# Cross-channel attention: ten of sixteen batches turned by VectorE, in a five-stage order

## What was changed

For ten batches (5 to 8 and 10 to 15, `on_vector`) both inputs are loaded from HBM a second time, in pairs, in 1 KB pieces laid out so that four 32x32-block transposes of 128x512 on VectorE give `xt` and `gt`; TensorE's 16 transposes and the two engines' copies out of PSUM go for these batches. Half of these loads are issued by ScalarE's queue. The low parts (`x_lo`, `g_lo`) move from VectorE to GpSimd. `xt` and `gt` get two slots, raw inputs six, outputs eight (four and two before). The order has five stages: in step i batch i is turned, `gram` runs for i-1, `uv` and scores for i-2, softmax, `y` and `t` for i-3, the last product for i-4. Stores are issued seven steps behind. The loops are unrolled, and the end has an order of its own, in which the second half of the last batch is computed, copied and stored as two quarters. 36 warm-up matmuls stand at the start (24 before).

```diff
-SLOTS = 4
-OUT_SLOTS = 2
+QUAD = 32
+RAW_SLOTS = 6
+SPLIT_SLOTS = 3
+OUT_SLOTS = 8
+STORE_LAG = 7
+PAIRS = 3
-WARM = 24
+WARM = 36
+VECTOR_GROUPS = ((5, 6), (7, 8), (10, 11), (12, 13), (14, 15))
...
+        xz = sb("xz", [P, PAIRS, 2, N])
+        gz = sb("gz", [P, PAIRS, 2, N])
...
+        x_turn = x.rearrange("b (a k) (q m) -> q k (b a) m", a=QUADS, q=QUADS)
+        g_turn = ctx.rearrange("b (a k) (q m) -> q k (b a) m", a=QUADS, q=QUADS)
+        def load_turned(eng, src, dst, loaded, pair, quads):
+            first, count = VECTOR_GROUPS[pair][0], len(VECTOR_GROUPS[pair])
+            for q in quads:
+                into = dst[q * QUAD:(q + 1) * QUAD, pair % PAIRS, 0:count, :]
+                eng.dma_start(into.rearrange("p e (a m) -> p (e a) m", a=QUADS),
+                              src[q][:, QUADS * first:QUADS * (first + count), :]).then_inc(loaded[pair % PAIRS], 16)
...
+        first_steps = (2, 4, 6)
+        issued_in = {first_steps[group] if group < PAIRS else VECTOR_GROUPS[group - PAIRS][-1] + 1: group
+                     for group in range(len(VECTOR_GROUPS))}
...
         @block.gpsimd
...
+            for b in range(B):
+                raw_slot, slot = b % RAW_SLOTS, b % SPLIT_SLOTS
+                if b >= SPLIT_SLOTS:
+                    pool.wait_ge(half_done, 2 * (b - SPLIT_SLOTS) + 2)
+                pool.wait_ge(x_hi_ready, b + 1)
+                nc.gpsimd.tensor_tensor(x_lo[:, slot, :], x_raw[:, raw_slot, :], x_hi[:, slot, :].bitcast(F32),
+                                        ALU.subtract).then_inc(x_lo_ready, 1)
+                pool.wait_ge(g_hi_ready, b + 1)
+                nc.gpsimd.tensor_tensor(g_lo[:, slot, :], g_raw[:, raw_slot, :], g_hi[:, slot, :].bitcast(F32),
+                                        ALU.subtract).then_inc(g_lo_ready, 1)
...
         @block.sync
...
+            for i in range(2, B):
+                for b in range(5, B):
+                    if i == max(2, b - 1 if b in on_vector else b - 3):
+                        if b >= RAW_SLOTS:
+                            sp.wait_ge(x_lo_ready, b - RAW_SLOTS + 1)
+                            sp.wait_ge(g_lo_ready, b - RAW_SLOTS + 1)
+                        load_plain(b)
+                group = issued_in.get(i)
+                if group is not None:
+                    if group >= PAIRS:
+                        pair_turned(sp, group - PAIRS)
+                    load_turned(sp, x_turn, xz, xz_loaded, group, (0, 1))
+                    load_turned(sp, g_turn, gz, gz_loaded, group, (0, 1))
+                if i >= STORE_LAG:
+                    store(i - STORE_LAG)
+            for b in range(B - STORE_LAG, B - 1):
+                store(b)
+            last_slot = (B - 1) % OUT_SLOTS
+            sp.wait_ge(half_copied, 2 * B - 1)
...
         @block.tensor
...
+            def last_quarter(cols, ps):
+                b = B - 1
+                slot = b % SPLIT_SLOTS
+                parts = [(t_hi, 0, x_hi), (t_hi, 1, g_hi), (t_hi, 0, x_lo), (t_hi, 1, g_lo), (t_lo, 0, x_hi), (t_lo, 1, g_hi)]
+                for n, (w, which, moving) in enumerate(parts):
+                    last = nc.tensor.matmul(ps, w[:, b % 2, which, :], moving[:, slot, cols], start=(n == 0),
+                                            stop=(n == len(parts) - 1))
+                last.then_inc(quarter_done, 1)
...
+            for i in range(2, B + 1):
+                g, s, y, l = i - 1, i - 2, i - 3, i - 4
+                if l >= 0:
+                    last_product(l, 0)
+                    if l != B - 4:
+                        last_product(l, 1)
+                    uv_product(s)
+                if i in on_tensor:
+                    turn_half(i, 0)
+                if s >= 0 and l < 0:
+                    uv_product(s)
+                if y >= 0 and i not in on_tensor:
+                    y_product(y)
+                if g >= 0:
+                    gram_half(g, 0)
+                if y >= 0 and i in on_tensor:
+                    y_product(y)
+                if i in on_tensor:
+                    turn_half(i, 1)
+                if y >= 0:
+                    t_product(y)
+                if g >= 0:
+                    gram_half(g, 1)
+                if s >= 0:
+                    s_product(s, s_ps)
+            last_product(B - 4, 1)
+            uv_product(B - 1)
+            last_product(B - 3, 0, 0, 3)
+            y_product(B - 2)
+            pe.wait_ge(xt_copied, 2 * len(on_tensor))
+            s_product(B - 1, last_s_ps)
+            last_product(B - 3, 0, 3, 6)
+            t_product(B - 2)
+            last_product(B - 3, 1)
+            last_product(B - 2, 0, 0, 3)
+            y_product(B - 1)
+            last_product(B - 2, 0, 3, 6)
+            t_product(B - 1)
+            last_product(B - 2, 1)
+            last_product(B - 1, 0)
+            pe.wait_ge(half_copied, 2 * B - 2)
+            last_quarter(third, out_ps[:, third])
+            pe.wait_ge(gt_ready, 2 * on_tensor[-1] + 2)
+            last_quarter(fourth, gt_ps[:, 0:HALF // 2])
...
         @block.scalar
...
+            for i in range(B + 1):
+                s, y, l = i - 2, i - 3, i - 4
+                group = issued_in.get(i)
+                if s >= 0:
+                    gram_high(s)
+                if y >= 0:
+                    exponents(y)
+                if s >= 0:
+                    split_hi(s, x_raw, x_loaded, x_hi, x_hi_ready)
+                if group is not None:
+                    if group >= PAIRS:
+                        pair_turned(act, group - PAIRS)
+                    load_turned(act, x_turn, xz, xz_loaded, group, (2, 3))
+                if l >= 0:
+                    evacuate(l, 0)
+                if l >= 0 and l != B - 4:
+                    evacuate(l, 1)
+                if group is not None:
+                    load_turned(act, g_turn, gz, gz_loaded, group, (2,))
+                if s >= 0:
+                    copy_uv(s)
+                if i in on_tensor:
+                    copy_xt(i, 0)
+                if group is not None:
+                    load_turned(act, g_turn, gz, gz_loaded, group, (3,))
+                if s >= 0:
+                    split_hi(s, g_raw, g_loaded, g_hi, g_hi_ready)
+                if i in on_tensor:
+                    copy_xt(i, 1)
+                if y >= 0:
+                    t_high(y)
+                if i == 1:
...
         @block.vector
...
+            def turn_half(b, half, src, loaded, dst, turned):
+                pair = [b in group for group in VECTOR_GROUPS].index(True)
+                at = VECTOR_GROUPS[pair].index(b)
+                dve.wait_ge(loaded[pair % PAIRS], 64 * (pair // PAIRS) + 64)
+                dve.wait_ge(gram_done, b - 1)
+                blocks = src[:, pair % PAIRS, at, :].rearrange("p (a j i) -> p j a i", a=QUADS, i=QUAD)
+                first = half * TILES // 2
                 cols = slice(half * HALF, (half + 1) * HALF)
+                nc.vector.transpose(dst[:, b % 2, cols].rearrange("p (j a k) -> p j a k", a=QUADS, k=QUAD),
+                                    blocks[:, first:first + TILES // 2, :, :]).then_inc(turned, 1)
...
+            def normalise(y):
+                dve.wait_ge(exp_done, 2 * y + 2)
+                nc.vector.reciprocal(row_inv[:, :], row_sum[:, :]).then_inc(inv_done, 1)
+                dve.wait_ge(inv_done, y + 1)
+                nc.vector.tensor_tensor(probs[:, :, :], probs[:, :, :],
+                                        row_inv[:, :].unsqueeze(2).to_broadcast([P, 2, P]),
+                                        ALU.mult).then_inc(probs_ready, 1)
...
+            for i in range(B + 1):
+                g, y = i - 2, i - 3
+                if y >= 0:
+                    mask_scores(y, s_ps)
...
+                if g >= 0:
+                    gram_low(g)
+                if i in on_vector:
+                    turn_half(i, 0, xz, xz_loaded, xt, xt_turned)
+                if y >= 0:
+                    normalise(y)
+                if i in on_vector:
+                    turn_half(i, 0, gz, gz_loaded, gt, gt_ready)
+                    turn_half(i, 1, xz, xz_loaded, xt, xt_turned)
+                if i in on_tensor:
+                    copy_gt(i, 0)
+                if y >= 0:
+                    copy_y(y)
+                if i in on_vector:
+                    turn_half(i, 1, gz, gz_loaded, gt, gt_ready)
+                if y >= 0:
+                    sum_t(y)
+                if i in on_tensor:
+                    copy_gt(i, 1)
+                if y >= 0:
+                    t_low(y)
+            gram_low(B - 1)
+            mask_scores(B - 2, s_ps)
+            normalise(B - 2)
+            copy_y(B - 2)
+            mask_scores(B - 1, last_s_ps)
+            sum_t(B - 2)
+            normalise(B - 1)
+            t_low(B - 2)
```

(179 more changed lines are left out.)

337 lines of the change are left out of this document (112 added, 225 removed).

## The program it belongs to

```
rgb, geo = x, ctx with the last two axes swapped          # (16, 1024, 128)
heads(x, w) = (x @ w.T).reshape(b, n, 8, d).transpose(0, 2, 1, 3)
xca(q, k, v):
    attn = softmax(einsum('bhni,bhnj->bhij', q, k) * d**-0.5, axis=-1)
    return einsum('bhnd,bhde->bhne', v, attn), heads merged
res_p2r = xca(heads(rgb, wq_rgb),   heads(geo, wk_point), heads(geo, wv_point)) @ proj_p2r.T
res_r2p = xca(heads(geo, wq_point), heads(rgb, wk_rgb),   heads(rgb, wv_rgb))   @ proj_r2p.T
out = (rgb + res_p2r).T + (geo + res_r2p).T               # (16, 128, 1024)
```

## Where the time went without the edit

| what | value |
|---|---|
| time, median of 3 | 145.25 us |
| profiled execution, span | 144.7 us |
| PE busy (share of the span) | 135.4 us (94%) |
| PEld busy | 123.4 us (85%) |
| DVE busy | 99.1 us (68%) |
| ACT busy | 92.6 us (64%) |
| POOL busy | 2.0 us (1%) |
| DMA moved | 25.80 MB, mean 178 GB/s; queue 1's packets 52.2% of 16 engines' span |

### Profiler output for the unedited kernel

How to read it: one execution, slowest core, us unless ns; L and a number is a source line. 1 busy time by engine, 2 the same in 40 slices (tenths; PEclk the granted TensorE clock), 3 DMA queues, 4 the chain that set the end, 5 groups by cost and what they waited for, 6 DMA issues and landing times. The chain is left out here.

```text
span 144.7 us, 3130 instructions
## 1 busy us (share of the span) xinstructions
PE 135.4 (94%) x968; PEld 123.4 (85%) x968; DVE 99.1 (68%) x245; ACT 92.6 (64%) x207; POOL 2.0 (1%) x11
## 2 busy tenths in 40 slices
PE   7599889999999999999999999999999999997871
PEld 7399778999999998999999998989999998986560
DVE  0125797678686977777786878777785969777740
ACT  3125948675766767785876767686867677582821
POOL 5000000000000000000000000000000000000000
PEclk9959999999999999999999999999999999999998
DMA  4999243431919467482828475583927730303033
GB/s 132 246 418 417 96 140 150 147 147 31 348 61 248 191 183 249 142 289 60 296 86 263 172 239 196 165 270 89 310 53 245 317 147 0 145 0 150 2 147 145
DMA packets 7642, 25.80 MB, mean 178 GB/s; under 512 B 849, under 2 KB 977, under 8 KB 7633
## 3 DMA queue, kind: packets, MB, share of 16 engines
q1 hardware_dynamic: 7632, 25.69, 52.2%
HBM read 17.30 MB, written 8.39 MB: 178 GB/s over the span
## 5 line engine op out<-in xcount | busy, mean ns | idle before, releaser
L383 DVE COPY gt<-gt_ps 128x512 f32<-128x512 f32 x32 | 22.1, 691 | 18.1 <-PE gt_ps L228 18.1
L238 PE MATMUL gu_ps<-gt,xt 128*128 128x128 f32 x256 | 34.5, 281 | 0.0
L238 PEld LDWEIGHTS gu_ps<-gt,xt 128*128 128x128 f32 x256 | 33.2, 198 | 1.2
L372 ACT COPY out_sb<-out_ps 128x512 f32<-128x512 f32 x32 | 17.7, 587 | 18.0 <-DMA out_dram<-out_sb 11.0
L387 DVE TENSOR_TENSOR x_lo<-x_raw,x_hi 128x1024 fp32r<-128x1024 f32 x16 | 19.6, 1226 | 4.1 <-ACT x_hi L327 4.1
L318 ACT COPY xt<-xt_ps 128x512 f32<-128x512 f32 x32 | 18.9, 589 | 5.0 <-PE xt_ps L228 4.9
L354 ACT ACTIVATE expd<-scores,min_neg 128x128 f32<-128x128 f32 x32 | 12.6, 395 | 12.8 <-DVE min_neg L427 12.8
L228 PE MATMUL xt_ps<-ident,x_raw 128*128 128x128 f32 x128 | 19.3, 273 | 1.1 <-DMA x_raw<-in_x_dram 1.1
L228 PE MATMUL gt_ps<-ident,g_raw 128*128 128x128 f32 x128 | 19.8, 278 | 0.6 <-DMA g_raw<-in_ctx_dram 0.6
L387 DVE TENSOR_TENSOR g_lo<-g_raw,g_hi 128x1024 fp32r<-128x1024 f32 x16 | 19.5, 1216 | 0.0
L228 PEld LDWEIGHTS xt_ps<-ident,x_raw 128*128 128x128 f32 x128 | 15.4, 142 | 3.2 <-DMA x_raw<-in_x_dram 1.3
(11 more groups left out here) (51 smaller groups left out, 193.1 us busy)
## 6 DMA issues: line engine op xcount, KB each, us to landing
x_raw<-in_x_dram SPq DMA_DIRECT2D x15, 512.0 KB, 3.5
g_raw<-in_ctx_dram SPq DMA_DIRECT2D x15, 512.0 KB, 5.3
out_dram<-out_sb SPq DMA_DIRECT2D x15, 512.0 KB, 5.9
x_raw<-in_x_dram SPq DMA_DIRECT2D x2, 256.0 KB, 3.8
g_raw<-in_ctx_dram SPq DMA_DIRECT2D x2, 256.0 KB, 4.4
out_dram<-out_sb SPq DMA_DIRECT2D x2, 256.0 KB, 2.0
w_sb<-in_weights_dram SPq DMA_DIRECT2D x1, 384.0 KB, 7.1
w_sb<-in_weights_dram SPq DMA_DIRECT2D x1, 128.0 KB, 5.0
```

The source lines that it names most:

```text
L238: last = nc.tensor.matmul(gram_ps, xt[:, cols], gt[:, cols], start=(t == 0), stop=(t == TILES - 1))
L372: nc.scalar.copy(out_sb[:, slot % OUT_SLOTS, cols], out_ps[:, cols]).then_inc(half_copied, 1)
L383: nc.vector.tensor_copy(gt[:, cols], gt_ps[:, cols]).then_inc(gt_copied, 1)
```

## On the chip

Run time went down by 14.1%.

The changed kernel takes 125.25 us (median of 4 runs, 124.72 to 130.28) against 145.31 us beside it (4 runs): 0.859 of the time, 95% interval 0.8536 to 0.8645, which is 20.1 us less. The ratio leaves out the run at 130.28 us, which stands apart from the other three (median 124.76 us). The profiled execution took 125.73 us, its span is 123.7 us.

A forecast was written before the change was run, and what follows sets the result against it. TensorE was taken as the limit, busy all 53.00 us mid-span: 145.25 less 15.8 us of transposes gives 129.5, and 2 to 3 us of idle time returned leads to 126.5 us, between 121.5 and 134.

The forecast's parts named there:

- The main term: TensorE, transposes of x and g: 0.79 us per half batch, 1.58 a batch, 15.8 us for ten, all coming off.
- The new ends: End of the kernel: written-out drain and quarter stores return 2 to 3 us of that and other idle time, from 9.3.
- The other engines fit: Engines beside TensorE: their work must fit steps of about 6.4 us instead of 8; VectorE 74 us, ScalarE about 90.
- the feared end near 155 us: GpSimd subtractions: two inputs cost double, 9.3 us a batch, the limit for 16 batches; slower by over 1%: 0.08.
- ScalarE held TensorE for a microsecond: Steps that issue loads: ScalarE, the tightest neighbour at about 90 us, may hold TensorE for a microsecond.
- DMA "should fit": DMA engines: traffic grows from 25.8 to about 36 MB, partly small packets, and should fit with loads issued several steps ahead.

## Review

### Why the prediction was right, and where its sum was off

The time fell to 125.25 us because ten batches' transposes left TensorE, which was the full engine before (busy for 53.00 of 53 us in the middle) and still is after (32.00 of 32 us). With all sixteen batches put back on TensorE and the rest of the change kept, the kernel took 142.36 us: the ten batches are worth 17.1 us of 20.1. The mechanism was forecast as it came; both terms of its sum were too small, and one assumption, that the loads fit, held by a thin margin.

- **The main term was too small.** The forecast took 15.8 us for ten batches, from three starts of instructions in one half step (0.79 us). Whole steps after the change are 8.04 us with the transposes and 6.28 without: 1.76 us a batch, 17.6 us for ten. The half that was read was the shorter one: the other half of the same step took 0.87 us. The distance between the same instruction of two steps is the better ruler.
- **The new ends.** The forecast gave 2 to 3 us for a written-out drain, quarter stores and other idle time. The kernel with all batches on TensorE stands 3.5 us under the kernel before timed beside it (145.82 us), with TensorE as busy, 135.4 us: what went is idle time, 9.3 us of the span before against 5.0. At the end of the span 2.5 us of it went (5.6 us in which PE was not busy from 125 us on before, 3.1 us from 120 us on with all batches on TensorE), and in the first 24 us 1.8 (3.7 against 1.9). In the head the granted clock, 0.84 from 8 to 16 us before, is also 1.00 after, and it stays so with 24 warm-up matmuls in place of 36. The quarter stores, named by the forecast, are not shown to be in it: one half in their place cost 0.16 us, within the runs' ranges. What the five stages, GpSimd's part and the written-out end each gave was not separated.
- **The other engines fit, as forecast.** VectorE was put at 74 us and has 74.1; its 40 transposes take 0.69 us each, the price of a copy of that size. GpSimd's subtractions were put at 2.3 us and take 2.38, so the feared end near 155 us, with two inputs costing GpSimd double, did not come. That this move is needed was shown by putting the subtractions back on VectorE: 148.21 us, slower than before.
- **ScalarE held TensorE for a microsecond, as forecast, but not through its work.** It was put at about 90 us with its issues and is busy for 84.3 without them. In the profiled execution, of 125.73 us, it stood still for 2.2 us while issuing a second load, and TensorE waited 1.06 us. With the same bytes brought to all 128 partitions (which leaves out the turned layout) this wait vanished and the time was 124.74 us: 17.6 us under the 142.36, which is ten times 1.76. Two runs of the changed kernel itself took 124.72 and 124.76 us, so what the wait costs other executions is not shown; it also vanished with loads into 32 partitions when batches 6 to 15 were turned on VectorE in place of 5 to 8 and 10 to 15, which spaces the second loads evenly (124.78 us).
- **DMA "should fit" was nearly wrong.** It fits ten batches with nothing to spare. The forecast counted bytes (36 MB) and not the rate: loads into 32 partitions ran at 216 GB/s where one queue issued them all, plain loads and stores at 413. Eleven batches took 130.96 us where TensorE's sum says 123.5; all second loads on one queue took 136.29. Split over two queues, as the change has them, the loads of ten batches come in time, and so the sum held; as the forecast had not worked the rate out, that was partly luck.

### What to carry to other kernels

Here the work taken off the one full engine came off the time in full, because every neighbour stayed under the new step; add up each neighbour's work per step, as here for VectorE (busy 5.0 us of 6.28), before moving the next piece. For loads count the rate by the partitions each transfer reaches, not the bytes alone: a slow transfer also delays the plain loads queued behind it and the engine that issues it. When time scatters from run to run (here 124.7 to 130.3 us), look for a resource that is just full: the nine kernels here with second loads into 32 partitions each spread over 1.5 to 12.1 us in four runs, the two with the loads over all partitions over 0.4 and 0.6 us, and the two edits without second loads over 0.2 and 0.4 us. (The kernel before, also without, spread over 1.1 us.)

### What the runs showed of the hardware

**Loads into 32 partitions.** A stream of 256 KB loads into 32 partitions each moved at 216 GB/s from one queue in 1 KB pieces (17 to 27 us). From two queues, mixed with plain loads, from 24 to 72 us, the mixture moved at 241 and 257 GB/s with 4 KB rows and at 299 GB/s with 1 KB pieces; with the same 1 KB pieces into 128 partitions it moved at 355 GB/s. Larger pieces, which I had suspected first to be the cure, did not raise the rate. The Trainium skill, page SBUF — State Buffer, section "Door 1: The DMA port swizzle", says that partitions 0 to 31 or 0 to 63 reach only 8 of 16 ports, about 218 GB/s at most for large transfers; the 216 GB/s agree. Bringing the right data in the turned order to 128 partitions in one transfer was not tried.

**An issue can block.** A queue that is behind holds its engine: two of ScalarE's issues took 3.03 us at 46 us of the changed kernel, and 0.38 and 0.40 us with the loads into 128 partitions. Two rows of ScalarE and its queue, from the timeline of the changed kernel:

```profile
46.02 3.03 ACTq L158 DMA_DIRECT2D gz<-in_ctx_dram  x2
...
49.15 1.04 ACT L446 CAST g_hi<-g_raw 128x1024 fp32r<-128x1024 f32 x1 [2.27 <-issue]
```

**VectorE behind GpSimd.** The normalising product, which reads two SBUF inputs, takes 0.42 to 0.43 us in 13 of its 16 executions. The other three started 0.39 to 1.06 us before the end of a subtraction on GpSimd and took 0.68, 0.67 and 1.35 us. The first and the last of them in the timeline of the changed kernel:

```profile
50.27 2.41 POOL L210 TENSOR_TENSOR g_lo<-g_raw,g_hi 128x1024 fp32r<-128x1024 f32 x1 [2.39 <-ACT g_hi L446]
...
52.27 0.68 DVE L585 TENSOR_TENSOR probs<-probs,row_inv 128x256 f32<-128x256 f32 x1
...
111.91 2.40 POOL L207 TENSOR_TENSOR x_lo<-x_raw,x_hi 128x1024 fp32r<-128x1024 f32 x1 [2.09 <-ACT x_hi L446]
...
113.25 1.35 DVE L585 TENSOR_TENSOR probs<-probs,row_inv 128x256 f32<-128x256 f32 x1
```

The three ended 0.27 to 0.29 us after GpSimd's instruction (the last at 114.60 us, GpSimd's at 114.31), as if they had waited for it. Of the 13 others, 12 lie between two of GpSimd's instructions, and one starts 0.09 us before the end of one. With GpSimd's subtractions gone, none of the 16 took over 0.43 us, while the transposes, with one input, took 0.66 to 0.70 us beside GpSimd all along. The Trainium skill, page SBUF — State Buffer, section "Who interferes with whom", says that a VectorE instruction with two SBUF inputs contends with a GpSimd instruction that reads SBUF; these rows agree.
